# Layer 1 of a three-layer graph attention sums layer-normed rows and a column of ones in place of projected rows and separate denominators

## The edit

Layer 0's output rows are layer-normed, so their 64 channels sum to zero. Layer 1 now attends over channels 0 to 62 of these rows themselves, and the 64th column is ones, so the same main product gives 63 sums and the denominator. The turn at the block's end multiplies by `turnw`, whose row c is W's row c less W's last row (twice, for the two halves of `acc`), and whose last column picks the ones. The denominator products of layer 1, their evacuation and their turn are gone there. Layers 0 and 2 keep theirs. The feature sum of layer 1 is formed by channel and then goes through `turnw` as well, and its evacuation stands four steps later in every layer. The products behind layer 0's tail leave out the 64 columns of the projected features.

```diff
+        turnw = sb("turnw", [P, CE])
+        diffs = xin[0:C, 3, :]
...
+            nc.scalar.activation(turnw[:, 0:C], misc[:, 0:C], ACT.Copy).then_inc(s_twe, 1)
...
             def sums_out(l, b, par):
-                act.wait_ge(s_pair, (blk(l, b) + 1) * (NT // 2))
+                if l == 1:
+                    act.wait_ge(s_main, quad(l, b, NT // QUAD))
+                else:
+                    act.wait_ge(s_pair, (den_blocks(l, b) + 1) * (NT // QUAD))
                 nc.scalar.activation(acc_s[:, :], acc[:, :], ACT.Copy).then_inc(s_acce, 1)
...
-                        nc.scalar.activation(feat[:, d, bass.ds(b * RT + 2 * i, 2), 0:C], v[:, :, 0:C], ACT.Copy)
+                        if l == 0:
+                            if b == 0 and i == 0:
+                                act.wait_ge(s_one, 1)
+                            nc.scalar.activation(feat[:, d, bass.ds(b * RT + 2 * i, 2), 0:C - 1],
+                                                 hn[:, 2 * i:2 * i + 2, 0:C - 1], ACT.Copy)
+                        else:
+                            nc.scalar.activation(feat[:, d, bass.ds(b * RT + 2 * i, 2), 0:C], v[:, :, 0:C], ACT.Copy)
...
-                if t == T_DEN:
+                if t == T_DEN and l != 1:
                     denominators_out(l, b)
...
-                        if b == 0 and t == T_FSUM:
+                        if b == 0 and l == 1 and t == T_FSUM:
+                            act.wait_ge(s_fs1, 1)
+                            nc.scalar.activation(acc_s[0:C, 0:P], misc[0:C, 0:P], ACT.Copy).then_inc(s_fs1e, 1)
+                        if b == 0 and t == T_FSUM + 4:
...
+            nc.tensor.matmul(misc[:, 0:C], diffs, wcat[0:C, 0, 0:C], start=True, stop=True).then_inc(s_tw, 1)
...
             def feature_sum(l, j):
+                if l == 1:
+                    mm = nc.tensor.matmul(misc[0:C, 0:P], feat[:, 1, j, 0:C], ones[:, :], start=(j == 0),
+                                          stop=(j == NT - 1))
...
             def sums(l, b, k):
 
                 main(l, b, 2 * k)
-                main(l, b, 2 * k + 1)
-                denominators(l, b, k)
+                mm = main(l, b, 2 * k + 1)
+                if l == 1:
+                    mm.then_inc(s_main, 1)
+                else:
+                    mm.then_inc(s_pair, 1)
+                    denominators(l, b, k)
...
                     for r in range(RT):
+                        if l == 1:
+                            mm = nc.tensor.matmul(misc[:, r * CE:(r + 1) * CE], acc_s[:, r * P:(r + 1) * P],
+                                                  turnw[:, :], start=True, stop=True)
+                            continue
                         nc.tensor.matmul(misc[:, r * CE:r * CE + C], acc_s[:, r * P:(r + 1) * P], halves[:, 0:C],
...
-                            mm = nc.tensor.matmul(misc[:, r * WC:(r + 1) * WC],
-                                                  ht[:, (2 * i + r) * P:(2 * i + r + 1) * P], wcat[:, l, :],
+                            w = C if l == 0 else 0
+                            mm = nc.tensor.matmul(misc[:, r * WC + w:(r + 1) * WC],
+                                                  ht[:, (2 * i + r) * P:(2 * i + r + 1) * P], wcat[:, l, w:WC],
...
+                        if b == 0 and l == 1 and t == T_FSUM + 3:
+                            pe.wait_ge(s_fs1e, 1)
+                            nc.tensor.matmul(misc[:, 0:CE], acc_s[0:C, 0:P], turnw[0:C, :], start=True,
+                                             stop=True).then_inc(s_fsum, 1)
...
+            for h in range(2):
+                ins = dv.tensor_scalar(diffs[:, h * C:(h + 1) * C], ident[0:C, 0:C], ident[0:C, C - 1:C], None,
+                                       ALU.subtract)
+            ins.then_inc(s_sp, 1)
+            dv.tensor_tensor(turnw[:, C:CE], ident[:, C - 1:C], ident[:, P - 1:P], ALU.add).then_inc(s_sp, 1)
...
                     node_products(1)
+                    dv.memset(feat[:, 1, :, C - 1:C], 1.0).then_inc(s_one, 1)
```

More of the change, by code:

```diff
@@ L200, in build @@
         s_wcat = sem("wcat_done")
+        s_sp = sem("row_differences_ready")
+        s_tw = sem("turning_weights_made")
+        s_twe = sem("turning_weights_out")
+        s_fs1 = sem("feature_sum_by_channel")
+        s_fs1e = sem("feature_sum_by_channel_out")
         s_x0 = sem("x_landed")
@@ L207, in build @@
         s_pte = sem("prep_turned_out")
+        s_one = sem("ones_column_set")
         s_feat0 = sem("entity_features_landed")
@@ L291, in freed, with den_blocks @@
             return tile(l, b, last) - NT + 1
+        def den_blocks(l, b):
+            return b if l == 0 else (l - 1) * NB + b
         def quad(l, b, k):
@@ L514, in _ @@
                 nc.scalar.activation(wcat[:, l - 1, C:C + 2], misc[0:CE, 0:2], ACT.Copy).then_inc(s_wcat, 1)
+            act.wait_ge(s_tw, 1)
+            nc.scalar.activation(turnw[:, 0:C], misc[:, 0:C], ACT.Copy).then_inc(s_twe, 1)
             act.wait_ge(s_w0, 1)
@@ L640, in _ @@
             pe.wait_ge(s_setup, SEQ_SETUP)
+            pe.wait_ge(s_sp, 2)
             for l in range(NLAYER):
@@ L659, in _ @@
             pe.wait_ge(s_wcat, 2)
+            pe.wait_ge(s_sp, 1)
+            nc.tensor.matmul(misc[:, 0:C], diffs, wcat[0:C, 0, 0:C], start=True, stop=True).then_inc(s_tw, 1)
+            pe.wait_ge(s_twe, 1)
             pe.wait_ge(s_q0, 1)
@@ L703, in feature_sum @@
             def feature_sum(l, j):
+                if l == 1:
+                    mm = nc.tensor.matmul(misc[0:C, 0:P], feat[:, 1, j, 0:C], ones[:, :], start=(j == 0),
+                                          stop=(j == NT - 1))
+                    if j == NT - 1:
+                        mm.then_inc(s_fs1, 1)
+                    return
                 mm = nc.tensor.matmul(misc[:, 0:CE], ones[:, :], feat[:, l % 2, j, :], start=(j == 0),
@@ L718, in main @@
                                           start=(k == 0), stop=(k == NT // 2 - 1))
-                mm.then_inc(s_pair, 1)
+                return mm
             def denominators(l, b, k):
                 if k == 0 and not (l == 0 and b == 0):
-                    pe.wait_ge(s_dene, blk(l, b))
+                    pe.wait_ge(s_dene, den_blocks(l, b))
                 for i in range(QUAD):
@@ L763, in tail_step @@
                     pe.wait_ge(s_acce, blk(l, b) + 1)
-                    pe.wait_ge(s_dene, blk(l, b) + 1)
+                    if l != 1:
+                        pe.wait_ge(s_dene, den_blocks(l, b) + 1)
                     for r in range(RT):
+                        if l == 1:
+                            mm = nc.tensor.matmul(misc[:, r * CE:(r + 1) * CE], acc_s[:, r * P:(r + 1) * P],
+                                                  turnw[:, :], start=True, stop=True)
+                            continue
                         nc.tensor.matmul(misc[:, r * CE:r * CE + C], acc_s[:, r * P:(r + 1) * P], halves[:, 0:C],
@@ L868, in _ @@
             dve.wait_ge(s_zero, 15)
+            dve.wait_ge(s_const, 6)
+            for h in range(2):
[3 more added lines that the diff above has]
+            dv.tensor_tensor(turnw[:, C:CE], ident[:, C - 1:C], ident[:, P - 1:P], ALU.add).then_inc(s_sp, 1)
             for s in range(2):
```

## What the kernel has to compute

```python
def layernorm(x): m = mean(x); v = var(x); return (x - m) / sqrt(v + 1e-5)

# layer 0: attends over the entity rows, with values that are the entity rows themselves
scores = ((x @ W) @ a1)[:, None] + ((ent @ W) @ a2)[None, :]
e = where(adj > 0, leaky(scores, 0.2), -9e15)
x = layernorm(x + elu(softmax(e, axis=1) @ ent + x))

# layers 1 and 2 (i = 0, 1), h starts as x
Wh = h @ W[i]
e = leaky(Wh @ L1 @ a + (Wh @ L2 @ a).T + lb @ a, 0.2)
att = softmax(where(adj > 0, e, -9e15), axis=1)
h = 0.2 * x + 0.8 * elu(att @ Wh)
# then x = layernorm(x + concat(x, h1, h2) @ mlp_w + mlp_b)
```

## Baseline

| | us |
|---|---|
| time, median of 3 runs | 3828.65 (3826.26 to 3828.78) |
| the profiled execution | 3827.47 |
| its span | 3825.7 |
| TensorE busy | 3542.9 (93%) |
| VectorE busy | 2898.3 (76%) |
| ScalarE busy | 2247.2 (59%) |
| TensorE, main products (L717) | 1497.8 |
| TensorE, masks (L680) | 903.6 |
| TensorE, denominators (L726) | 820.0 |

### Its profile

How to read it: one execution, slowest core, us unless ns; L and a number is a source line. 1 busy time by engine, 2 the same in 40 slices (tenths; PEclk the granted TensorE clock), 3 DMA queues, 4 the chain that set the end, 5 groups by cost and what they waited for, 6 DMA issues and landing times. The chain is left out here.

```text
span 3825.7 us, 54496 instructions
## 1 busy us (share of the span) xinstructions
PE 3542.9 (93%) x21133; PEld 1136.5 (30%) x21133; DVE 2898.3 (76%) x5279; ACT 2247.2 (59%) x3947; POOL 116.3 (3%) x138
## 2 busy tenths in 40 slices
PE   1689999999999979999999999997999999999998
PEld 0323233323232324332332232323323323323322
DVE  4578888888888656777777777775777877877876
ACT  0356667667766744655655665663556556556555
POOL 0000000000000000000000000000000000000000
PEclk9999999999999988999999999997999999999999
DMA  8999999999999511122121121111111111111110
GB/s 258 292 350 338 327 337 333 336 335 332 337 338 333 170 56 51 53 81 72 59 80 65 67 77 67 67 56 67 60 66 65 72 69 65 67 73 65 64 43 6
DMA packets 414101, 578.47 MB, mean 151 GB/s; under 512 B 294402, under 2 KB 315010, under 8 KB 389266
## 3 DMA queue, kind: packets, MB, share of 16 engines
q1 hardware_dynamic: 409458, 564.40, 45.8%
q0 software_dynamic: 4384, 10.59, 0.9%
HBM read 430.10 MB, written 77.69 MB: 133 GB/s over the span
## 5 line engine op out<-in xcount | busy, mean ns | idle before, releaser
L538 ACT ACTIVATE prob<-eps,v2col 128x512 f32<-128x512 f32 x3072 | 1927.5, 689 | 1125.1 <-PE eps L680 1121.8
L1044 DVE SCALAR_TENSOR_TENSOR eps<-ua,v8col,cb 128x512 f32<-128x512 f32 x2800 | 1990.6, 754 | 619.2 <-ACT prob L538 609.6
L717 PE MATMUL acc<-prob,feat 128*64 128x512 f32 x6144 | 1497.8, 608 | 0.0
L680 PE MATMUL eps<-nt,nbig 128*128 128x512 fp8e4 x3072 | 903.6, 384 | 95.1 <-DVE eps L1044 95.0
L726 PE MATMUL den<-prob,ones 128*32 128x512 f32 x6144 | 820.0, 606 | 0.0
L717 PEld LDWEIGHTS acc<-prob,feat 128*64 128x64 f32 x6144 | 375.2, 136 | 744.8 <-issue 501.9
L680 PEld LDWEIGHTS eps<-nt,nbig 128*128 128x128 bf16 x3072 | 277.9, 101 | 780.9 <-DVE eps L1044 520.3
L883 DVE TENSOR_SCALAR mi<-stage 128x1024 uint8<-128x1024 int32 x512 | 351.8, 689 | 62.1 <-DMA stage<-in_adj_dram 61.9
L726 PEld LDWEIGHTS den<-prob,ones 128*32 128x32 f32 x6144 | 121.0, 108 | 626.6 <-issue 626.6
L892 DVE TENSOR_SCALAR edges<-nt 128x2048 int32<-128x2048 int32 x192 | 234.4, 1221 | 47.3 <-PE misc L690 32.5
L690 PE MATMUL misc<-edges,oneh 128*32 128x512 fp8e4 x3072 | 191.1, 391 | 71.7 <-DVE edges L892 56.9
(11 more groups left out here) (140 smaller groups left out, 1251.6 us busy)
## 6 DMA issues: line engine op xcount, KB each, us to landing
stage<-in_adj_dram SPq DMA_DIRECT2D x512, 512.0 KB, 6.3
nt<-nt_d SPq DMA_DIRECT2D x128, 1024.0 KB, 5.0
nt_d<-nt SPq DMA_DIRECT2D x64, 1024.0 KB, 7.1
ub<-u_d SPq DMA_DIRECT2D x48, 256.0 KB, 5.5
xy_d<-xin POOLq DMA_DIRECT2D x32, 256.0 KB, 2.8
xin<-xy_d SPq DMA_DIRECT2D x32, 256.0 KB, 2.9
nt<-mi SPq DMA_TRANSPOSE x256, 6.7
xin<-in_x_dram SPq DMA_DIRECT2D x16, 128.0 KB, 6.1
```

Of the source, the lines that this page charges most:

```text
L538: nc.scalar.activation(prob[:, j % TS, :], eps[:, j % ES, :], ACT.Exp, bias=v2col[:, j:j + 1]).then_inc(s_p, 1)
L680: nc.tensor.matmul(et, nbig[:, :], half_block(nt[:, par, m, :], m, o), start=False, stop=True, skip_group_check=True).then_inc(s_z, 1)
L717: mm = nc.tensor.matmul(acc[h:h + C, :], feat[:, l % 2, j, 0:C], prob[:, j % TS, :], start=(k == 0), stop=(k == NT // 2 - 1))
L1044: dv.scalar_tensor_tensor(eps[:, j % ES, :], ua[:, par, :], v8col[:, j:j + 1], cb[:, par, :], ALU.add, ALU.max).then_inc(s_fill, 1)
```

## A guess before measuring

TensorE was taken to bound layer 1. A block falling from 76.3 to 64 us saves 197 us over 16 blocks, 204 us with layer 0, giving 3,622 us, 8 in 10 between 3,570 and 3,680.

## Timing with the edit

Change in run time: -4.6%.

The changed kernel takes 3649.47 us (median of 4 runs, 3647.5 to 3656.04) against 3827.45 us of the kernel before (median of 4 runs). The ratio is 0.9535, 95% interval 0.9523 to 0.9546: about 178 us, 4.7%, are gone.

What follows compares the result with a forecast made beforehand.

Steps and rivals of the forecast that it cites:

- The turn: Layer 1, end of each block: the turning products of the denominators go, 1.3 us a block less on TensorE.
- The cost of the products: Layer 1: the removed denominator products take 17.0 us of TensorE a block, 243 us in the 1,090 us window.
- the block would gain clearly less: Layer 1: the gain won't be full, because VectorE's score starts and work outside the steady state keep a block at 64 us.
- The block before: Layer 1 before the change: a block takes 76.3 us, TensorE working 72.7 of them, with 3.6 us without TensorE.
- The block after: Layer 1 after the change: a block takes 64 us, 48 in the steady state plus most of both engines' other work.
- quiet group: Layer 1 steady state: four tiles take 3.0 us instead of 3.83, with TensorE needing about 2.8 and VectorE 2.75.
- The work of VectorE outside the quiet groups: Layer 1: edges, tail and head take VectorE 11 us a block outside the steady state.
- What becomes of TensorE's work: Layer 1: subtracting 17.0 and 1.3 us of removed products leaves TensorE 54.4 us a block, from 72.7.
- The clock: Layer 1: TensorE's gaps lower its granted clock from 0.98 to 0.75 throughout; block 77 us, kernel 3,840 us; slower: 0.02.
- VectorE was forecast to become the busier engine: Layer 1: TensorE keeps 54.4 us of work a block, now below VectorE's 56.5.
- Layer 0's smaller products: Layer 0: half the columns of the next-feature products go, saving an estimated 7 us in all.

## Looking back

### Why the prediction came out right, and which steps were off

**The main cause.** The time fell by 178 us because TensorE no longer forms the denominators in layer 1, where it set the pace. With these products put back alone, unread by anything, the kernel took 3813.0 us, so they account for 164 us; the other 15 us stayed, nearly all from the cheaper turn (0.9 us a block). The cut by layers agrees: layer 1 took 1203.9 us and takes 1027.6, layers 0 and 2 are the same within a few microseconds. The forecast was 3,622 us, from 3,570 to 3,680; measured were 3649.5. (The saving of 204 us taken from the time before, 3828.65 us, gives 3,625; taken from the span, 3825.7 us, it gives 3,622.) Of the saving, 197 us were forecast for layer 1, where it is 176, and 7 for layer 0.

**The cost of the products** was said to be 17.0 us of TensorE a block, and that is what they measure (153.42 us in nine blocks, before and when put back). That the block would gain clearly less was said too: with the products put back it takes 71.4 us, without them 61.4, a gain of 10.0 us for 17.0 us of work.

**The block before was sized wrongly, and this is the step that was furthest off.** The prediction divided a window of 1,090 us by 14.3 blocks and got 76.3 us a block with 3.6 us of idle TensorE. The window began 27 us before layer 1 did, and the change of layers is in it: layer 1 has some 47 us outside its 16 blocks (1203.9 us less 16 times 72.3). Between evacuations of the sums a block took 72.3 us, with 1.8 us idle. **The block after** was then forecast at 64 us, 48 for 16 quiet groups (four key tiles with nothing else between them) and 16 for the rest, and is 61.4. A quiet group takes 2.84 us and not 3.0, which is the whole difference (45.4 for 16 of them); the rest comes to 16.0 us, as forecast, though the loss of clock described below is in it. The work of VectorE outside the quiet groups had been put at 11 us, where its own terms, 56.5 less 16 times 2.75, give 12.5. The error of the block before is 4.0 us, that of the block after 2.6, in opposite directions on the saving: 12.3 us a block was forecast and 10.9 measured. That they partly cancel is luck, and the end fell into the range partly through it.

**What becomes of TensorE's work.** The prediction subtracted busy times: 17.0 us for the products and 1.3 for the turn, leaving 18.3 us less in a block. TensorE's busy time fell by 14.0, from 70.5 to 56.5. Two reasons are in the traces. The denominators had overlapped with neighbouring products: in the kernel before TensorE's other records alone cover 55.9 us of a block, so only 14.6 of the 17.0 us were time in which nothing else ran on it. And the other work did not shrink, though the turn became cheaper. The main products, unchanged in number, grew by 1.3 us a block (279.0 to 290.8 us in nine), through the clock. The masks grew by 1.4 us (161.3 to 173.9 us in nine), though a single one takes 386 ns where it took 382: more of them come one by one and overlap less.

**The clock** was named as the way to end slower, with 0.75 throughout layer 1. It happened on a small scale: in 15 of the 16 blocks, after VectorE's work on the next block's maxima had left TensorE little work (0.77 us in 2 us in the block looked at), the granted clock fell from 1.00 to 0.50, the lower level of 1.2 GHz, and a group of sums took up to 3.27 us instead of 1.94. With eight idle-time products added in that place the clock stayed at 1.00, a block took 59.9 us instead of 61.4, and the kernel 3625.3 us: the loss of clock costs the change 24 us. The Trainium skill, in "TensorE: Matmul & The Clock Gate", section "HAM oscillation — how this bites in real kernels", describes a kernel that waits for data in every turn of its loop and loses the full clock each time; the trace agrees in kind, with 0.50 once in a block, and here the wait was for VectorE and came as several short ones.

**VectorE was forecast to become the busier engine**, with 56.5 us a block against TensorE's 54.4. It is the other way round: TensorE works 56.5 of the 61.4 us and VectorE 54.4, and the two now share the limit. TensorE waits for VectorE's score starts (36.4 us in nine blocks, 11.4 before), and VectorE for the exponentials that free the banks (54.4 us in nine, 125.3 before); its idle time fell from 17.0 to 7.0 us a block. With its four edge masks of 1.22 us made twice, the changed kernel lost 66 us, or 1.10 us for each, nearly their full length; the kernel before lost 35 us from the same. So VectorE's room had not been as free before as 17 us of idle time suggests. How the remaining idle time divides between the short ring of banks and the order of the steps was not isolated.

**The smaller terms.** The turn was credited with 1.3 us a block; it gives 0.9 (a block takes 71.4 us with the denominator products back, and 72.3 before). Layer 0's smaller products were credited with 7 us. They gave 0.08 us a block (77.36 to 77.28), and four records of them went only from 0.71 to 0.66 us when the moving columns fell from 130 to 66: their weight loads, 0.52 us for four, did not shrink. The Trainium skill, in "TensorE: Matmul & The Clock Gate", section "LDWEIGHTS (loading the stationary operand)", has the load's time go by the stationary columns, and these stayed at 128; the trace agrees, a mean of 189 ns a load in layer 0 before and 190 after. The Trainium skill's formula in that section, the number of columns over 1.2 in ns, gives an estimate of 107 ns for 128 columns; these float32 loads take nearly twice that, and the measurement decides.

### What to carry to other kernels

The busy time removed from the bounding engine was not the gain here: 17.0 us a block bought 10.0. Find the period of the steady group before and after (here 3.83 and 2.84 us) and how often it occurs, count periods between two marks of the same kind and not across a change of stage, and then ask which engine was only just hidden. When TensorE stops being the limit, look at its clock wherever it waits in short pieces for another engine; a few useless products in those waits gave 24 us here.

### What was not expected of the hardware

No single wait of TensorE at the place where the clock falls is longer than 0.8 us; the granted clock still went to 0.50 for some three microseconds, in the same place of 15 of the 16 blocks. Work that fills such waits cost nothing: 120 extra products of 512 columns, and the kernel was 24 us faster. Four records of float32 products, two products, with 66 moving columns took 0.66 us together and with 130 took 0.71.
